# Graph attention, heads 1 to 15: GpSimd masks six of sixteen tiles instead of five

### Which function is being tuned?

```python
seq = (x @ W_seq).reshape(N, H, DH)              # N = 2048, H = 16, DH = 32
score1 = jnp.einsum('nhd,d->hn', seq, a1)
score2 = jnp.einsum('nhd,d->hn', seq, a2)
scores = score1[:, :, None] + score2[:, None, :]
scores = jax.nn.leaky_relu(scores, negative_slope=ALPHA)
scores = scores + (1.0 - adj)[None, :, :] * MASK_VAL
attn = jax.nn.softmax(scores, axis=-1)
hidden = jnp.einsum('hij,jhd->ihd', attn, seq).reshape(N, D_IN)
hidden = hidden @ W_out + b_out
return jax.nn.elu(hidden)
```

### What does the change do?

GpSimd's tiles are now 2, 5, 7, 10, 13 and 15, and ten tiles are made by halves: 0, 1, 3, 4, 6, 8, 9, 11, 12 and 14. VectorE makes the six maxima ahead of the halves of its made tiles number 0, 2, 4, 5, 7 and 9 (`MAXIMA`), where it made five, each ahead of every second made tile. As the counts are even now, the slot of a tile no longer depends on the head.

```diff
     shared = nb == 2
-    GROUPS = T // 3
+    POOL_TILES, MAXIMA = (2, 5, 7, 10, 13, 15), (0, 2, 4, 5, 7, 9)
+    MADE_TILES = tuple(t for t in range(T) if t not in POOL_TILES)
+    GROUPS = len(POOL_TILES)
...
-    tile_of = lambda n: n // 2 * 3 + n % 2
+    tile_of = lambda n: MADE_TILES[n]
     MADE = T - GROUPS
-    slot_of = lambda n, par: (n + 1 - par) % 2
+    slot_of = lambda n: n % 2
...
                 for k in range(GROUPS):
-                    v = slot_of(k, par)
+                    v = slot_of(k)
                     pool.wait_ge(max_done, h * GROUPS + (k + 1 - GROUPS))
-                    nc.gpsimd.tensor_tensor(Wt[:, v], Wt[:, v], m.adj[:, 3 * k + 2], ALU.mult).then_inc(pool_done, 1)
+                    nc.gpsimd.tensor_tensor(Wt[:, v], Wt[:, v], m.adj[:, POOL_TILES[k]], ALU.mult).then_inc(pool_done, 1)
...
                 def maximum(k):
-                    ahead = 3 * (k - 2) + 2 if k >= 2 else 3 * (k - 2 + GROUPS) + 2 - T
+                    ahead = POOL_TILES[k - 2] if k >= 2 else POOL_TILES[k - 2 + GROUPS] - T
                     dve.wait_ge(mm_done, h * T + (ahead + 1 + 2))
-                    nc.vector.tensor_scalar(Wt[:, slot_of(k, par)], cb[:, par], Gs[:, par, 3 * k + 2:3 * k + 3], 1.0,
+                    nc.vector.tensor_scalar(Wt[:, slot_of(k)], cb[:, par], Gs[:, par, POOL_TILES[k]:POOL_TILES[k] + 1], 1.0,
                                             ALU.mult, ALU.max).then_inc(max_done, 1)
...
                     for n in range(MADE):
-                        if n % 2 == 0 and n // 2 < GROUPS:
-                            maximum(n // 2)
+                        if n in MAXIMA:
+                            maximum(MAXIMA.index(n))
                         prob_half(n, 0)
                         prob_half(n, 1)
                         if n == 5:
                             finish(h - 1, 1 - par)
...
-                    elif jt % 3 < 2:
-                        n = jt // 3 * 2 + jt % 3
-                        tile_ = Pt[:, slot_of(n, par)]
+                    elif jt in MADE_TILES:
+                        n = MADE_TILES.index(jt)
+                        tile_ = Pt[:, slot_of(n)]
                         pe.wait_ge(prob_done, h * (2 * MADE) + (2 * n + 2 + 2 + T - 2 * MADE))
                     else:
-                        tile_ = Wt[:, slot_of(jt // 3, par)]
-                        pe.wait_ge(pool_done, h * GROUPS + (jt // 3 + 1))
+                        k = POOL_TILES.index(jt)
+                        tile_ = Wt[:, slot_of(k)]
+                        pe.wait_ge(pool_done, h * GROUPS + (k + 1))
```

More of the change, by code:

```diff
@@ L531, in prob_half @@
                         dve.wait_ge(mm_done, h * T + (ahead + 1 + 2))
-                    nc.vector.scalar_tensor_tensor(Pt[:, slot_of(n, par), cols_of(half)], passed(half), 1.0, m.adj[:, jt, cols_of(half)],
+                    nc.vector.scalar_tensor_tensor(Pt[:, slot_of(n), cols_of(half)], passed(half), 1.0, m.adj[:, jt, cols_of(half)],
                                                    ALU.add, ALU.mult).then_inc(prob_done, 1)
                 def maximum(k):
-                    ahead = 3 * (k - 2) + 2 if k >= 2 else 3 * (k - 2 + GROUPS) + 2 - T
+                    ahead = POOL_TILES[k - 2] if k >= 2 else POOL_TILES[k - 2 + GROUPS] - T
                     dve.wait_ge(mm_done, h * T + (ahead + 1 + 2))
-                    nc.vector.tensor_scalar(Wt[:, slot_of(k, par)], cb[:, par], Gs[:, par, 3 * k + 2:3 * k + 3], 1.0,
+                    nc.vector.tensor_scalar(Wt[:, slot_of(k)], cb[:, par], Gs[:, par, POOL_TILES[k]:POOL_TILES[k] + 1], 1.0,
                                             ALU.mult, ALU.max).then_inc(max_done, 1)
```

### What did one profiled run look like?

How to read it: one execution, slowest core, us unless ns; L and a number is a source line. 1 busy time by engine, 2 the same in 40 slices (tenths; PEclk the granted TensorE clock), 3 DMA queues, 4 the chain that set the end, 5 groups by cost and what they waited for, 6 DMA issues and landing times. The chain is left out here.

```text
span 3532.9 us, 39449 instructions
## 1 busy us (share of the span) xinstructions
PE 3190.9 (90%) x14712; PEld 1346.1 (38%) x14712; DVE 2656.6 (75%) x3718; ACT 2092.8 (59%) x2205; POOL 537.2 (15%) x274
## 2 busy tenths in 40 slices
PE   7799999797799999786999999889999998899988
PEld 3222222263344444442444444444444443322223
DVE  4699999676999999858999999762422334388884
ACT  2577777445899999627998998232111112377762
POOL 1167666330000000000000000110000000011100
PEclk9899999897899999997999999999999999999999
DMA  6100000212112111122111111220111104100101
GB/s 161 38 30 30 36 24 36 70 44 72 18 31 41 31 30 33 27 75 92 37 44 39 36 36 36 84 81 24 42 45 45 45 33 104 40 25 24 65 25 48
DMA packets 120325, 165.82 MB, mean 47 GB/s; under 512 B 38696, under 2 KB 72360, under 8 KB 115048
## 3 DMA queue, kind: packets, MB, share of 16 engines
q1 hardware_dynamic: 82560, 138.91, 11.4%
q0 software_dynamic: 37632, 25.17, 4.9%
HBM read 158.36 MB, written 30.87 MB: 54 GB/s over the span
## 5 line engine op out<-in xcount | busy, mean ns | idle before, releaser
L204 PE MATMUL banks<-arena 128*128 128x512 f32 (+4 forms) x2736 | 950.0, 500 | 55.9 <-ACT arena L1761 12.0
L653 PE MATMUL banks<-arena 128*32 128x512 f32 x7168 | 812.3, 600 | 65.0 <-DVE arena L532 45.1
L1577 DVE SCALAR_TENSOR_TENSOR arena<-arena 128x2048 bf16<-128x2048 f32 x272 | 642.4, 2362 | 1.1
L204 PEld LDWEIGHTS banks<-arena 128*128 128x128 f32 (+3 forms) x2736 | 431.2, 174 | 525.6 <-issue 466.2
L1722 ACT ACTIVATE arena<-arena 128x2048 uint8<-128x2048 f32 x240 | 480.1, 2001 | 149.2 <-DVE arena L1595 91.0
L1727 ACT ACTIVATE arena<-arena 128x2048 int8<-128x2048 f32 x240 | 478.4, 1993 | 0.0
L1414 PE MATMUL banks<-arena 128*128 128x512 f32 x1024 | 447.0, 594 | 17.2 <-ACT arena L1742 17.2
L653 PEld LDWEIGHTS banks<-arena 128*32 128x32 f32 x7168 | 207.1, 110 | 635.5 <-issue 386.8
L397 ACT ACTIVATE banks<-arena 128x1024 f32<-128x1024 f32 x330 | 369.1, 1119 | 124.1 <-DVE arena L532 120.5
L1365 PE MATMUL banks<-arena 128*128 128x512 bf16 (+1 forms) x1280 | 424.4, 479 | 0.0
L532 DVE SCALAR_TENSOR_TENSOR arena<-banks,arena 128x1024 f32<-128x1024 f32 x330 | 388.2, 1218 | 13.0 <-PE banks L653 0.9
(11 more groups left out here) (172 smaller groups left out, 2647.1 us busy)
## 6 DMA issues: line engine op xcount, KB each, us to landing
arena<-adjT POOLq DMA_DIRECT2D x48, 512.0 KB, 14.3
arena<-c SPq DMA_DIRECT2D x24, 1024.0 KB, 4.5
arena<-adjT SPq DMA_DIRECT2D x16, 1024.0 KB, 6.3
arena<-adj SPq DMA_DIRECT2D x16, 1024.0 KB, 5.1
arena<-x SPq DMA_DIRECT2D x12, 1024.0 KB, 9.9
x<-arena SPq DMA_DIRECT2D x32, 256.0 KB, 2.0
y<-arena SPq DMA_DIRECT2D x32, 256.0 KB, 3.4
arena<-L_U SPq DMA_DIRECT2D x4, 1024.0 KB, 7.7
```

Of the source, the lines that this page charges most:

```text
L204: last = nc.tensor.matmul(out, lhsT, rhs, start=(n == 0), stop=(n == len(pairs) - 1))
L653: last = nc.tensor.matmul(sums(par, b)[i * Q:(i + 1) * Q, :], Vs[:, par, jt, b * Q:(b + 1) * Q], tile_[:, i * BANK:(i + 1) * BANK], start= ...
L1577: return own.put(nc.vector.scalar_tensor_tensor(masked[:, :], Es[u][:, :], tables[u][:, PLUS, h:h + 1], Es[u][:, :], ALU.is_gt, ALU.mult, ...
```

### What were the times without the change?

| | |
|---|---|
| time, median of 3 | 3536.72 us (3533.08 to 3539.15) |
| the profiled execution | 3535.09 us, its span 3532.9 us |
| TensorE matmul | 3190.9 us busy, 90% |
| VectorE | 2656.6 us busy, 75% |
| ScalarE | 2092.8 us busy, 59% |
| GpSimd | 537.2 us busy, 15% |
| line 532, halves on VectorE | 330 times, 388.2 us, mean 1218 ns |
| line 397, halves on ScalarE | 330 times, 369.1 us, mean 1119 ns |
| line 339, multiplies on GpSimd | 75 times, 308.1 us, mean 4109 ns |

### Did it help?

New time over old: 1.0089, so slower.

The kernel after takes 3568.66 us (median of 4, 3562.82 to 3569.91), beside 3535.86 us before (median of 4, 3533.08 to 3539.15): 32.8 us between the medians. The ratio worked out over the executions is 1.0089, 95% interval 1.0072 to 1.0107: slower by 0.9%, clear of the spread. The profiled execution took 3569.91 us, its span is 3567.8 us.

The account below looks back on a forecast made before the run. VectorE, busy 96.95 of 100 us, was taken as the bound; 48 us of waits less 17 us given back made 31 us slower, 3568 us. The stated prediction was 3567 us, range 3553 to 3574.

Parts of the forecast that it names:

- a sum of +31 us: Over fifteen heads: 48 us of maxima waiting for multiplies less 17 us that VectorE gets back, giving 3568 us.
- a maximum waits for the multiply it meets: On VectorE, a maximum only two halves behind another waits 1.65 us for GpSimd's multiply, 29 times, 48 us.
- That VectorE sets the pace here: In the 100 us window VectorE is busy 96.95 us and bounds this part; TensorE's 9 us idle adds nothing.
- One tile less by halves against one maximum more frees 1.15 us a head: On VectorE, two halves fewer save 2.43 us, one more maximum costs 1.278: 17 us gained over fifteen heads.
- Each of the two maxima waits 1.65 us for the multiply: At each head's fourth maximum and the next head's first, 1.84 us of multiply remain: 15 plus 14 waits, 48 us.
- the wait is the overlap less 0.19 us: Where VectorE's maximum meets GpSimd's work: read from a gather with overlap 0.54 us and cost 0.35 us.
- All of the loss lies in this attention, 31 us: The whole predicted slowdown, 48 less 17 us, came from the changed heads; no term was given for anywhere else.
- The strongest way to the other side: Long multiply lets VectorE's maximum through, only the gather does not: 8 us gained, 3529 us; faster had chance 0.10.
- GpSimd has idle time for the sixth tile: GpSimd, busy 69.26 of 100 us, takes 4.10 us more a head within its idle time.

### Why was the prediction right?

The prediction was 3567 us with a range of 3553 to 3574, from a sum of +31 us; measured were 3568.66 us and +32.8 us. The mechanism, that a maximum waits for the multiply it meets, was right. That the number is only 2 us off is in part luck: three sizes were off, as told below, and their misses offset each other.

**The main cause, shown.** A maximum on VectorE cannot work while a GpSimd multiply runs. The change put two of a head's six maxima only two halves behind the maximum before, where they meet the multiply of that earlier maximum. The fourth maximum then takes 2.32 us and the next head's first 2.70 us, instead of 1.28. With the idle time ahead of them the two cost 3.61 us a head, while the tile moved to GpSimd gives back 1.79 us: a head became 1.82 us longer. With those two multiplies cut to 64 columns (the rest of the two tiles left unmasked) and everything else as it is, the two maxima took 1.28 and 1.29 us again and the kernel 3526.4 us, 42 us less than the kernel after. With the two multiplies in four pieces the fourth maximum took 1.29 and the other 2.00 us, and the kernel 3545.8 us. With the kernel before's own work and only its fourth maximum moved close behind the third, that maximum took 2.33 us and the kernel 3565.3 us, beside 3536.1 us; part of those 29 us is a lower clock of TensorE, which this order brought in most heads.

**That VectorE sets the pace here: right.** Each of its delays went into the head's length: a head took 33.65 us before and 35.47 us after, 1.82 us more; the prediction's sum was 31 us over 15 heads, 2.07 us. In the kernel after, the idle time that TensorE had did not add to it, as predicted.

**One tile less by halves against one maximum more frees 1.15 us a head: too small, it is 1.79.** The step took one tile's halves at half of the 4.85 us that four halves take in a row. VectorE's rows in the timeline after show more:

```profile
401.65 4.84 DVE L535 SCALAR_TENSOR_TENSOR arena<-banks,arena 128x1024 f32<-128x1024 f32 x4
...
406.41 1.28 DVE L541 TENSOR_SCALAR arena<-arena 128x2048 f32<-128x2048 f32 x1
...
433.66 2.34 DVE L535 SCALAR_TENSOR_TENSOR arena<-banks,arena 128x1024 f32<-128x1024 f32 x2
...
435.92 1.28 DVE L541 TENSOR_SCALAR arena<-arena 128x2048 f32<-128x2048 f32 x1
...
437.12 4.84 DVE L535 SCALAR_TENSOR_TENSOR arena<-banks,arena 128x1024 f32<-128x1024 f32 x4
```

A pair (the two halves of a tile) that directly follows another loses 0.24 us to ScalarE, which fills the same two parts of PSUM in turn: from the halves at 401.65 to the next maximum at 406.41 four take 4.76 us, and from those at 433.66 to the one at 435.92 two take 2.26 us, so that the second pair costs 2.50. Before, a head had eleven pairs in five runs, 5 x 2.26 + 6 x 2.50 = 26.30 us; now ten in seven runs, as maxima and the reciprocal's step stand between, 7 x 2.26 + 3 x 2.50 = 23.32 us. That is 2.98 us less, and a maximum costs 1.19 us to the next start (435.92 to 437.12, the ends overlap by a little). Not all of it can be had: with the two multiplies cut short a head takes 33.05 us, 0.60 us less than before, as VectorE then loses 0.39 and 0.77 us in front of the two maxima, waiting for TensorE to free the slot.

**Each of the two maxima waits 1.65 us for the multiply: a little too small, it is 1.8.** The rule behind it, that the wait is the overlap less 0.19 us, held: their work began 0.20 and 0.19 us before the multiply's end. But the pair of halves ahead of them took 2.26 us to the next start and not 2.43, so the wait began earlier. The wait shows in two parts. VectorE first stands idle 0.68 us (0.31 at the other place) for TensorE to free the slot, and then the maximum is long. The first part does not add to the second, since the multiply ends later than the slot comes free; where the multiply was cut short, only the first part was left. The account of a head: 3.61 us of waits less 1.79 us is 1.82 us, what was measured.

**All of the loss lies in this attention, 31 us: wrong, 27.0 us do.** The waits measure 29 times 1.81, 52.5 us, where the prediction had 48, and the gain 15 times 1.79, 27 us, where it had 17. With these sizes its own sum gives 26 us, and the attention that was changed became 27.0 us longer. Of the profiled difference of 34.9 us, 7.9 us lie elsewhere, and the prediction had nothing there: that they nearly fill the gap is luck. 7.5 us of them lie in the last layer's attention, where TensorE stops for 2.83 and 2.71 us in two heads with no wait for another engine ("issue"). With the two multiplies in quarters there was one such stop, with them cut short none, and none in the kernel before or with its one maximum moved, so the stops are not a matter of the changed schedule alone. The instruction queue moved 97 packets in the profiled run with two stops, 89 in the one with one, and 79 to 80 in the others; this may point to the fetch of instructions, and no run tests it. Whether the change brings the stops, or they come and go by execution, stays open; the kernel after's four executions spread over 7 us.

**The strongest way to the other side, that the long multiply lets the maximum through and the kernel takes 3529 us: it did not come about.** Its time is near that of the kernel in which the two multiplies were cut short, 3526.4 us. It took that to let the maxima through.

**GpSimd has idle time for the sixth tile: right, but it is not the quantity that counts.** It was busy 77.59 of 100 us after, 69.26 before. What it costs is when it runs, since in that time VectorE cannot make a maximum.

The Trainium skill, "SBUF — State Buffer", section "Who interferes with whom", says of a VectorE instruction in a mode that uses two pairs of ports, as `tensor_scalar` can, that whichever of it and the GpSimd instruction issues first gets the shared pair for the whole instruction and the other is blocked fully. The maxima of 2.32 and 2.70 us agree. So does the kernel with the two multiplies in four pieces: a maximum there waited for the piece in progress at most, and the piece behind it then waited for the maximum (2.22 and 2.13 us instead of 1.16).

### What carries over to other kernels?

Work moved from VectorE to GpSimd is not free where VectorE meanwhile has an instruction like this maximum, which reads and writes SBUF alone. The halves, which read one operand from PSUM, ran beside the multiply at their 1.21 us. Look for the places where such an instruction would fall within the other engine's time, and count the overlap less 0.2 us for each. Without the meeting the sixth tile brought 0.6 us a head (33.05 instead of 33.65 us, measured with the two multiplies cut short), and the meeting cost 2.4 us. Here a multiply ends about 5.5 us behind the start of its maximum, so the next maximum should not start earlier. Cutting the multiply in pieces helps, but makes GpSimd late and can move the meeting to the next maximum, as it did here (2.12 us).

### What did the runs show of the hardware?

- A maximum that waits for a multiply is recorded as one long busy instruction, not as idle time. If its own work takes 1.28 us, that work starts 0.19 to 0.20 us before the multiply's recorded end, in both places.
- TensorE's clock fell to 0.51 of full speed, its lower level of 1.2 GHz, at the end of 3.00 us of idle time, and was back at 1.00 in the window from 508 us. This came in the kernel before with one maximum moved, where the heads differ by up to 1.7 us: 35.2 us at a clock of 1.00, 36.9 us at 0.92. The head at 1.00 has 2.99 us of idle time in the same place, so that idle time did not always bring the fall. The Trainium skill, "TensorE: Matmul & The Clock Gate", section "What's actually happening", has the clock at 1.2 GHz when TensorE was idle; the windows with the fall agree.
- Where ScalarE fills and VectorE empties two parts of PSUM in turn, a pair of halves behind another takes 2.50 us, and not the 2.26 us of VectorE's own two halves. A maximum or the reciprocal's step between two pairs hides those 0.24 us.
